# Early attention with values as the stationary operand, scaling on GpSimd, norms in pieces; q and k of the layers read from PSUM

## The edit

Early attention: the rotary sum of two products was formed by accumulating two transposes; GpSimd now adds the products, and each block is transposed once. The weights after the exponential are scaled by the inverse sum on GpSimd ahead of their transpose, rather than the output behind it on VectorE. The value product has the values stationary and two heads' transposed weights as 256 moving columns, so its result is already transposed. Scores and projections share three PSUM banks (two before), value and output products two (one before). Layer norms of merge and ending are cut into segments (moments, root, application), the ending of a sequence lies in the next one's attention, and the next sequence's first five segments lie beside the last five of the one before. The gathers of expert results are issued per sequence.

Layers: the ScalarE copy is dropped and both products read PSUM; a q or k bank comes free after the second product. The order of stages in a tick is changed on every engine.

```diff
-    if i and (i - 1) % 4 < 3:                                  # attention_tensor, rope part
+    if i >= 2 and (i - 2) % 4 < 3:
...
+        e.wait_ge(S.roped_pool, r + 1)
         for j in range(QUAD):
-            turn(e, turned[bank][:, j * P:(j + 1) * P], prod[r % 2][:, 0, j, :], stop=False)
-            ins = turn(e, turned[bank][:, j * P:(j + 1) * P], prod[r % 2][:, 1, j, :], start=False)
+            ins = turn(e, turned[bank][:, j * P:(j + 1) * P], prod[r % 2][:, 0, j, :])
...
-        for k in range(t + 1):                                 # per head
-            ins = mm(e, summed[:, 0:DH], prob2T[g % 2][:, k, :],
-                     v2[:, k, (h // 2) * DH:(h // 2 + 1) * DH], start=k == 0, stop=k == t)
+        for k in range(t + 1):                                 # per two heads
+            ins = mm(e, summed[bank][:, 0:2 * P], v2[:, k, g * DH:(g + 1) * DH], prob2T[u % 2][:, k, :, :],
+                     start=k == 0, stop=k == t)
...
-        for j in range(QUAD):
-            ins = turn(e, turned[bank][:, j * P:(j + 1) * P], o2[:, g * QUAD + j, :])
...
-    e.tensor_scalar(o2[:, h, :], summed[:, 0:DH], m[:, 3:4], None, ALU.mult).then_inc(S.norm2_dve, 1)
+    e.tensor_copy(o2T[:, 2 * g:2 * g + 2, :], summed[summed_at["pv", u][0]][:, 0:2 * P].rearrange(
+        "p (h q) -> p h q", h=2)).then_inc(S.o2T_dve, 1)
...
+        def attention_gpsimd(e, b):
...
+    e.tensor_tensor(w[:, 0, :, :], w[:, 0, :, :], w[:, 1, :, :], ALU.add).then_inc(S.roped_pool, 1)
...
+    e.tensor_scalar(prob2[g % 4][:, 0:n], prob2[g % 4][:, 0:n], soft2[g % 5][:, 3:4], None,
+                    ALU.mult).then_inc(S.norm2_pool, 1)
...
     for b in range(SEQS):                                      # early_turns
+        for seg in range(ROPE_SEGMENTS + STEPS):
+            if b == 0 or seg >= ROPE_SEGMENTS + STEPS - tail:
+                turns.append(("attention", b, seg))
+            if seg >= tail and b + 1 < SEQS:
+                turns.append(("attention", b + 1, seg - tail))
+            if b and seg in ENDING_AT:
+                turns.append(("ending", b - 1, ENDING_AT.index(seg)))
+            if b + 1 < SEQS and seg in MERGE_AT:
+                turns.append(("merge", b + 1, MERGE_AT.index(seg)))
...
-    return {"qk": (S.square_act, n + 1),                       # ring_freed
+    return {"qk": (S.cos_dve, n + 1),
...
-    e.activation(rot[k % 8][:, :, :], src, ACT.Copy).then_inc(S.raw_copied, 1)     # square
...
+    raw = ring[ring_at["qk", k][0]][:, :]                      # products
+    e.wait_ge(S.square_act, k + 1)
...
     e.tensor_tensor(sinp[k % 3][:, :, :].rearrange("p h (two d) -> p h two d", two=2),
-                    x[:, :, :].rearrange("p h (two d) -> p h two d", two=2)[:, :, ::-1, :],
+                    raw.rearrange("p (h two d) -> p h two d", two=2, d=half)[:, :, ::-1, :],
...
+    e.tensor_tensor(x[:, :, :], raw.rearrange("p (h d) -> p h d", d=DL),
+                    table[:, which, t, :].unsqueeze(1).to_broadcast([P, 8, DL]),
+                    ALU.mult).then_inc(S.cos_dve, 1)
...
     for X in range(LAST_TICK):                                 # TensorE, layers
-        at(probabilities, X - 3, 1)
         at(project_v, X, 0)
-        ending(finish, X, 0)
         at(project, X, 0)
         at(project_v, X, 1)
         at(project, X, 1)
+        ending(finish, X, 0)
+        at(weigh, X - 3, 1)
         at(rotate, X - 1, 0)
-        at(project, X, 2)
-        at(weigh, X - 3, 1)
         at(rotate, X - 1, 1)
         at(rotate, X - 1, 2)
+        at(rotate, X - 1, 3)
+        at(out, X - 3, 0)
+        at(project, X, 2)
         at(project, X, 3)
-        at(rotate, X - 1, 3)
         ending(finish, X, 1)
+        at(score, X - 1, 0)
         at(probabilities, X - 2, 0)
-        at(score, X - 1, 0)
-        at(out, X - 3, 0)
         ending(finish, X, 2)
         ending(finish, X, 3)
+        at(probabilities, X - 2, 1)
         at(out, X - 3, 1)
+        at(score, X - 1, 1)
         at(weigh, X - 2, 0)
-        at(score, X - 1, 1)
...
     for X in range(LAST_TICK):                                 # VectorE, layers
-        ending(finish, X, 0)
         at(products, X, 0)
         at(products, X, 1)
+        ending(finish, X, 0)
         at(divide, X - 3, 1)
+        ending(finish, X, 1)
         at(products, X, 2)
-        ending(finish, X, 1)
         at(products, X, 3)
         ending(finish, X, 2)
         ending(finish, X, 3)
+        at(soften, X - 1, 0)
         at(divide, X - 2, 0)
-        at(soften, X - 1, 0)
```

More of the change, by code:

```diff
@@ L80, in early_turns @@
     turns += [("merge", 0, seg) for seg in range(MERGE_SEGMENTS)]
+    tail = ROPE_SEGMENTS + TILES * HQ
     for b in range(SEQS):
[L82 to L85, removed]
+        for seg in range(ROPE_SEGMENTS + STEPS):
[7 more added lines that the diff above has]
+                turns.append(("merge", b + 1, MERGE_AT.index(seg)))
+    turns += [("ending", SEQS - 1, seg) for seg in range(ENDING_SEGMENTS)]
     return turns
 def early_users(turns):
-    proj, turned = [], []
+    proj, turned, scored, summed = [], [], [], []
     for part, b, seg in turns:
@@ L103, in early_users @@
                 turned.append(("x2T", b))
-        else:
[L105 to L113, removed]
+        elif part == "ending":
+            if seg == ENDING_SEGMENTS - 1:
+                turned.append(("x3T", b))
+        elif seg < ROPE_SEGMENTS:
+            if seg < 16:
+                scored.append(("qkv", b * 16 + seg))
+            if seg >= 2 and (seg - 2) % 4 < 3:
+                turned.append(("rope", b * 12 + (seg - 2) // 4 * 3 + (seg - 2) % 4))
+        else:
+            i = seg - ROPE_SEGMENTS
+            if i < TILES * HQ:
+                scored.append(("score", b * 32 + i))
+            if 3 <= i < TILES * HQ + 3:
+                turned.append(("prob2", b * 32 + i - 3))
+            if i >= 4 and i % 2:
+                summed.append(("pv", b * 16 + (i - 5) // 2))
+            if i > 4 and (i - 4) % HQ == 0:
+                summed.append(("wo", b * TILES + (i - 4) // HQ - 1))
+    return bank_turns(proj, 2), bank_turns(turned, 2), bank_turns(scored, 3), bank_turns(summed, 2)
 EARLY_SEMS = (
@@ L284, in build @@
         turns = early_turns()
-        proj_at, turned_at = early_users(turns)
+        proj_at, turned_at, scored_at, summed_at = early_users(turns)
         def early_freed(user):
@@ L703, in merge_tensor @@
             ins.then_inc(S.gate_b2_mm, 1)
-            yield
-            yield
-            yield
+            for _ in range(5):
+                yield
             bank, before = turned_at["x2T", b]
@@ L715, in merge_scalar @@
         def merge_scalar(e, b):
-            yield
-            yield
-            yield
+            for _ in range(6):
+                yield
             e.wait_ge(S.x2T_mm, b + 1)
@@ L772, in attention_tensor @@
                     ins.then_inc(S.rope2T_mm, 1)
                 yield
-            for i in range(TILES * HQ + 5):
+            for i in range(STEPS):
                 if i < TILES * HQ:
                     t, h = divmod(i, HQ)
-                    n, u = (t + 1) * P, b * 48 + 16 + i
+                    n = (t + 1) * P
+                    bank, before = scored_at["score", b * 32 + i]
+                    e.wait_ge(*early_freed(before))
                     if i == 0:
-                        e.wait_ge(S.rope2_dve, b * 12 + 12)
@@ L820, in attention_tensor @@
[L820 to L824, removed]
+                if i > 4 and (i - 4) % HQ == 0:
+                    u = b * TILES + (i - 4) // HQ - 1
+                    bank, before = summed_at["wo", u]
+                    e.wait_ge(*early_freed(before))
+                    e.wait_ge(S.o2T_dve, (u + 1) * HKV)
+                    if u == 0:
@@ L825, in attention_tensor, with attention_scalar @@
                         e.wait_ge(S.wo_in, 16)
                     for k in range(HQ):
-                        ins = mm(e, summed[:, 0:P], wo[:, k, :], o2T[:, k, :], start=k == 0, stop=k == HQ - 1)
+                        ins = mm(e, summed[bank][:, 0:P], wo[:, k, :], o2T[:, k, :], start=k == 0, stop=k == HQ - 1)
                     ins.then_inc(S.wo2_mm, 1)
                 yield
-            bank, before = turned_at["res2_tok", b]
-            e.wait_ge(*early_freed(before))
+        def attention_scalar(e, b):
+            for i in range(ROPE_SEGMENTS):
+                if i < 16 and i % 4 == 3:
+                    t = i // 4
+                    e.wait_ge(S.qkv2_mm, b * 16 + i + 1)
+                    if b and t == 0:
+                        e.wait_ge(S.pv2_mm, b * 16)
+                    e.activation(v2[:, t, :], scored[scored_at["qkv", b * 16 + i][0]][:, :], ACT.Copy).then_inc(
+                        S.v2_copied, 1)
+                if i >= 2 and (i - 2) % 4 < 3:
+                    t, c = divmod(i - 2, 4)
+                    r = b * 12 + t * 3 + c
+                    e.wait_ge(S.rope2T_mm, r + 1)
```

(131 more changed lines are left out.)

261 lines of the change are left out of this document (82 added, 179 removed).

## The computation

```python
# x: (4, 512, 128)
x = layernorm(x + L0_attn(x))                  # gated convolution and scan
x = layernorm(x + L0_ffn(x))                   # top-1 of 8 experts
x = layernorm(x + L1_attn(x))                  # "early attention"
x = layernorm(x + L1_ffn(x))                   # six "layers"

def L1_attn(x, Wq, Wk, Wv, Wo):                # 8 query heads, 4 key/value heads of 128
    q, k, v = heads(x @ Wq), heads(x @ Wk), heads(x @ Wv)
    q = q * cos + rotate_half(q) * sin         # the same for k
    s = causal(einsum('bhtd,bhsd->bhts', q, repeat(k, 2))) / sqrt(128)
    return merge(einsum('bhts,bhsd->bhtd', softmax(s), repeat(v, 2))) @ Wo

def L1_ffn(x, ...):                            # six times, 16 heads of 64, windows of 32
    for i in range(6):
        q, k, v = split(shift_tokens(x) @ Wqkv[i], 3)
        q, k = l2norm(q) * qs[i], l2norm(k) * ks[i]
        q = q * cos * scale + rotate_half(q) * sin * scale
        k = k * cos / scale + rotate_half(k) * sin / scale
        x = local_attention(q, k, v) @ Wo[i] + x
        xn = layernorm(shift_tokens(x)) * g[i] + bln[i]
        a, gate = split(xn @ W1[i] + b1[i], 2)
        x = a * gelu(gate) @ W2[i] + b2[i] + x
    return x
```

## Baseline

| what | value |
|---|---|
| median of three runs | 2563.88 us (2563.41 to 2565.93) |
| profiled execution, its own time | 2572.93 us |
| its span in the trace, granted clock | 2571.1 us, 0.946 |
| busy share of the span | PE 84%, DVE 78%, ACT 55%, POOL 39% |
| chain that ended last | PE 48%, DVE 28%, issue 14%, ACT 6%, POOL 2%, DMA 2% |
| 300 to 600 us (early attention), busy per 100 us | PE 81 to 84, DVE 50 to 52, ACT 37 to 40, POOL 0 |
| 1200 to 1300 us (layers), busy in 100 us | PE 91.5, DVE 95.4, ACT 65.2, POOL 51.0 |
| ACT's wait at L900 (copy of x3T) in 300 to 600 us | 28.4 us, 3 times, longest 9.5 |
| L1602 DVE sinp<-rot,table 128x512 x384 | 335.0 us, mean 872 ns |
| L1613 DVE rot<-rot,table 128x512 x384 | 337.9 us, mean 880 ns |
| L1609 DVE n<-sq x384 | 258.8 us, mean 674 ns |
| L1421 ACT rot<-ring 128x512 x384 | 233.1 us, mean 607 ns |
| L1546, L1539 POOL rot x384 each | means 1419 and 1091 ns |

### One profiled run, no edit

The page is one execution under the profiler, slowest core; times in us unless marked ns, Lnnn a source line. Parts: engine busy times, 40 slices in busy tenths (PEclk is TensorE's granted clock), DMA queues, the critical chain, the costliest instruction groups (busy, mean ns, idle before and its releaser), DMA issues.

```text
span 2571.1 us, 80906 instructions
## 1 busy us (share of the span) xinstructions
PE 2149.8 (84%) x33528; PEld 1368.1 (53%) x33528; DVE 2015.2 (78%) x4647; ACT 1407.9 (55%) x2717; POOL 1005.2 (39%) x881
## 2 busy tenths in 40 slices
PE   5466878778768988989998889989988999899885
PEld 2354656556545555555555555555555555555552
DVE  3503554545499999989999999999999998899983
ACT  3132434334455666656666665666666666676552
POOL 2212000000066555545555554555555555455440
PEclk8688999999889999999999999999999999999998
DMA  3063000000243343443334443353434433343320
GB/s 106 18 196 108 1 1 1 1 1 1 84 111 98 90 104 93 102 123 101 96 89 102 135 104 81 93 143 90 104 94 100 133 100 89 81 110 96 102 67 21
DMA packets 112651, 216.62 MB, mean 84 GB/s; under 512 B 12824, under 2 KB 25504, under 8 KB 111136
## 3 DMA queue, kind: packets, MB, share of 16 engines
q1 hardware_dynamic: 111264, 209.36, 30.3%
q0 software_dynamic: 1024, 2.10, 0.3%
HBM read 141.16 MB, written 57.68 MB: 77 GB/s over the span
## 4 chain that ended last, share of the span: by engine, by line
PE 48%; DVE 28%; issue 14%; ACT 6%; POOL 2%; DMA 2%; SPq 0%; DVEq 0%; POOLq 0%; ACTq 0%
PE ring L300 15%; PE ring L303 11%; PE slow L300 8%; PE av L300 8%; DVE sinp L1602 6%; DVE rot L1613 6%; PE sc L300 5%; DVE nw L446 2%; DVE soft L1583 2%; DVE n L1609 1%; DMA xf<-xT 1%; DVE stats L432 1%; DVE hT L1668 1%; DVE soft L930 1%; POOL rot L1546 1%
## 5 line engine op out<-in xcount | busy, mean ns | idle before, releaser
L1546 POOL TENSOR_TENSOR rot<-rot,sinp 128x512 f32<-128x512 f32 x384 | 544.8, 1419 | 583.0 <-DVE rot L1613 583.0
L300 PE MATMUL ring<-wl,xs 128*128 128x512 f32 x1152 | 577.7, 616 | 31.7 <-ACT sq L1424 24.5
L1539 POOL TENSOR_TENSOR rot<-rot,rn 128x512 f32<-128x512 f32 x384 | 406.8, 1091 | 271.4 <-DVE rn L466 271.4
L1602 DVE TENSOR_TENSOR sinp<-rot,table 128x512 f32<-128x512 f32 x384 | 335.0, 872 | 69.2 <-ACT rot L1421 69.2
L1613 DVE TENSOR_TENSOR rot<-rot,table 128x512 f32<-128x512 f32 x384 | 337.9, 880 | 0.0
L1421 ACT ACTIVATE rot<-ring 128x512 f32<-128x512 f32 x384 | 233.1, 607 | 171.8 <-PE ring L300 159.1
L300 PEld LDWEIGHTS ring<-wl,xs 128*128 128x128 f32 x1152 | 203.3, 198 | 177.0 <-issue 144.6
L1458 ACT ACTIVATE probT<-ring 128x512 f32<-128x512 f32 x192 | 117.8, 613 | 277.2 <-PE ring L303 277.2
L303 PEld LDWEIGHTS ring<-ident,rot 128*128 128x128 f32 x1536 | 183.4, 145 | 156.8 <-issue 97.5
L303 PE MATMUL ring<-ident,rot 128*128 128x128 f32 x1536 | 229.1, 284 | 39.0 <-POOL rot L1539 37.6
L1609 DVE TENSOR_REDUCE n<-sq 128x8 f32<-128x512 f32 x384 | 258.8, 674 | 0.0
(11 more groups left out here) (190 smaller groups left out, 3637.3 us busy)
## 6 DMA issues: line engine op xcount, KB each, us to landing
vw<-vd SPq DMA_DIRECT2D x384, 260.0 KB, 4.6
vd<-va SPq DMA_DIRECT2D x96, 520.0 KB, 3.0
wl<-in_wl SPq DMA_DIRECT2D x6, 2624.0 KB, 9.6
wb<-in_w SPq DMA_DIRECT2D x48, 256.0 KB, 3.4
xs<-xT SPq DMA_DIRECT2D x24, 128.0 KB, 5.4
xf<-xT SPq DMA_DIRECT2D x24, 128.0 KB, 2.2
xs<-xT SPq DMA_DIRECT2D x24, 127.8 KB, 5.5
xf<-xT SPq DMA_DIRECT2D x24, 127.8 KB, 2.5
```

What stands on the lines that cost most here:

```text
L300: return e.matmul(out, lhsT, rhs, start=start, stop=stop, skip_group_check=True)
L1539: e.tensor_tensor(x[:, :, :], x[:, :, :], rn[n % 3][:, PARTS[i] * 8:(PARTS[i] + 1) * 8].unsqueeze(2).to_broadcast([P, 8, DL]), ALU.mult).t ...
L1546: e.tensor_tensor(rot[k % 8][:, :, :], rot[k % 8][:, :, :], sinp[k % 3][:, :, :], ALU.add).then_inc(S.rot_pool, 1)
L1602: e.tensor_tensor(sinp[k % 3][:, :, :].rearrange("p h (two d) -> p h two d", two=2), x[:, :, :].rearrange("p h (two d) -> p h two d", two= ...
```

## Measured

Run time went down by 4.2%.

The changed kernel takes 2459.62 us, median of four runs (2458.20 to 2463.01), against 2564.9 us of the kernel before beside it: a ratio of 0.9577, with a 95% interval of 0.9555 to 0.9600, or 105 us less. The forecast was 2374 us, between 2270 and 2480. The profiled execution's span is 2457.7 us at a mean granted clock of 0.947.

What follows compares the result with a forecast made beforehand. The prediction took VectorE, busy 94%, to bound the layers, and a mostly TensorE chain with serial waits the early attention. 2564 less 110 (attention) and 80 (layers) gives 2374 us, between 2270 and 2480.

Steps and rivals of the forecast that it cites:

- Both mechanisms: Two added terms: early attention about 27 us per sequence, 110 us in all; layers 80 us net.
- Attention, less work for TensorE: Early attention: halved rope transposes save 6 us per sequence; wider value matmuls and 32 vanished output transposes together some 6 us.
- Attention, norms laid beside other work: Early attention: cutting both norms into pieces beside other segments recovers most serial waits, perhaps 14 us per sequence.
- Attention, scaling on an idle GpSimd hidden by a further step of lag: Early attention: scaling moves to idle GpSimd; an extra step of lag and a third score bank should hide it.
- Layers, cheaper products: Layers: two VectorE products of 872 and 880 ns become 688 with a PSUM source, 143 us at most over 384 times.
- VectorE bounds them: Layers: VectorE is busy 94% and sets their time; ScalarE, losing 384 copies of 607 ns, isn't binding.
- 80 us net: Layers: at most 143 us off the products, against q or k banks held through two products with three ring banks.
- a way to the other side: Layers: held banks make TensorE and VectorE take turns, 2.5 us on 96 ticks, 240 us, near 2610 us; slower 0.09.

## Afterwards

### Why the prediction was right on the side and long on the gain

The kernel became faster by 105 us where 190 were forecast. The time lies inside the stated range, near its slow end. Both mechanisms were there; both sizes were too large. The main cause, stated outright, by the traces: the early attention is 75 us shorter, by 49 us of TensorE's work and 27 us of its waiting, where 110 were forecast (its terms add to 26 us per sequence, 104 in all); the layers are 40 us shorter, as what is left of 183 us of VectorE's busy time, 149 of them in the two products, where 80 were forecast.

**Attention, less work for TensorE (forecast 12 us per sequence): right.** Halved rope transposes save 5.2 us per sequence, value products (103.2 to 85.6 us over four) 4.4, the output transposes that vanished 4.4 (their busy time in one sequence before): 14, of which 12 are left in TensorE's whole busy time. The price of a value product was wrong, though: each such float32 product stands in the trace as two instructions, so 80 products were 160 rows of the count and took 0.32 us each, not 0.14. Twice the columns took 0.53 us. Only the total came out near.

**Attention, norms laid beside other work (forecast 14 us per sequence, 56 in all): the mechanism right, the size not.** With only the turns put back as they were, the kernel took 35 us more than the changed one. So the pieces and the overlap are worth 35 us, not 56. The forecast took for loss what was partly overlapped: of the 8.8 us of the chain from the expert-bias matmuls to the normalised tokens, TensorE itself was idle for 3.7, and the 9.5 us at a sequence's end were ScalarE's wait, where TensorE was idle for 5.1. All waits of TensorE for normalised tokens came to 31.5 us over the four sequences before. The last sequence also has no next one to lie beside, so its ending still costs 5.1 us.

**Attention, scaling on an idle GpSimd hidden by a further step of lag: failed.** TensorE waits 19.4 us for scaled weights and 15.7 us for rope sums, so 35 us of new waits stand against the old ones removed, and idle time fell by 27 us only. GpSimd is slower at the work (1.56 us to scale 512 columns, where VectorE takes 0.49), but the lag hid most of that. It did not hide that GpSimd is no longer idle: the change also issues the gathers of expert results there, four in a row ahead of a scaling, and 12.2 of the 19.4 us are the three waits behind them. With the scaling alone moved to VectorE the wait was 7.0 us, about what the others came to on GpSimd, and the kernel took 11 us less. Moving the gathers and leaving the scaling was not tried, and the rope sum on GpSimd (1.27 us each) was not undone by itself.

**Layers, cheaper products: right in kind and size.** The products fell from 872 and 880 ns to 684 and 681, 149 us in all. Medians were alike (691 and 681 ns for the first), maxima were 1716 and 693. What vanished are collisions with GpSimd: each of the 174 long ones among the second products before overlaps a GpSimd instruction and none of the 210 short ones does, while now 273 overlap one and all are short. GpSimd's rotary sum fell too, from 1419 to 1272 ns. The Trainium skill, "SBUF — State Buffer", section "Who interferes with whom", states that a VectorE instruction with two SBUF inputs contends with a GpSimd instruction that reads SBUF, and that one with at most one SBUF input, outside the two-port modes, doesn't; this trace agrees, with the maxima of 1716 and 693 ns.

**Layers, "VectorE bounds them" and 80 us net (143 us off the products, less what the held banks cost): the step that failed.** VectorE was 93% busy, but TensorE 90%, right behind it. The four combinations of the two edits (where the products read, and the order of stages in a tick), by the length of the layer stage in each trace:

| layer stage, us | old order | new order |
|---|---|---|
| ScalarE copy, products from SBUF | 1871.8 (the kernel before) | 1941.6 |
| products from PSUM, bank held longer | 2014.5 | 1831.6 (the changed kernel) |

Reading PSUM in the old order costs 143 us: TensorE waits 213 us of 1500 for the second product to free a bank. The new order cuts that to 69 us, but by itself it costs 70 us. Reading PSUM within the new order then saves 110, and 40 are left. Why the new order costs 70 us with the copy was not settled. The 80 that I set down was one number for large effects of opposite sign, and only the products were priced; that the net came out with the right sign and at half the size was fortune. I had named a way to the other side: held banks, 2.5 us per tick, 2610 us. With the order of stages alone put back as it was, the kernel took 2643 us in spite of the attention's gain, 1.9 us per tick more than the changed kernel: the mechanism was real, and the order of stages, which I had read but not priced, is what kept it off.

**What sets the layers now.** With half of each value projection left out, TensorE was busy 66 us less and the kernel took 37 us less; with half of the columns left out of VectorE's sums of squares, VectorE was busy 86 us less and the kernel took 24 us less. VectorE's idle time in 1500 us rose from 105 to 221 us: ahead of the first product it waited 57 us for ScalarE's copy before and 113 us for ScalarE's square after, and 54.6 us now go to waits for the dense part's products from TensorE. So the two engines hand the path to each other within a tick. Whether the held banks or the order as such make up most of these waits was not tried.

### What to carry to other kernels

Reading PSUM directly spares two engines work but lengthens the time that a bank is held; with few banks, price the hold and the order of stages together, since here either change alone lost 70 to 143 us and both together won 40. When the bounding engine is 93% busy and the next one 90%, the second one soon limits: here 183 us taken from the first, with the order of stages changed for it, gave 40. A stretch of the chain, or another engine's wait, is not what the bounding engine loses: here its own idle time in them was 3.7 of 8.8 and 5.1 of 9.5 us. Before moving work to an idle engine, see what else is put into its queue: here four gathers ahead of the scaling made 12.2 of 19.4 us of waits, and the engine's slower pace stayed mostly hidden behind the lag.

### What the runs showed of the hardware that was not expected

GpSimd needed 1563 ns to scale 512 float32 columns by one value per partition and 602 ns for 128 columns, VectorE 487 and 294 ns.

The issue of a gather occupies GpSimd for 0.94 to 1.02 us, and four in a row hold the scaling behind them for 4.8 us (363.54 to 368.35). In the second sequence's steps of the changed kernel, GpSimd (start, us, what), the last two of the four:

```profile
366.12 0.95 POOL L779 DMA_INDIRECT yg<-sorted_y,slot  x1 [0.30 <-issue]
367.37 0.94 POOL L779 DMA_INDIRECT yg<-sorted_y,slot  x1 [0.30 <-issue]
368.35 3.73 POOL L967 TENSOR_SCALAR prob<-prob,soft 128x256 f32<-128x256 f32 x4
```

and TensorE behind it:

```profile
369.44 0.41 PE L323 MATMUL ring<-ident,prob 128*128 128x128 f32 x2 [3.68 <-POOL prob L967]
...
370.75 3.41 PE L320 MATMUL sc<-o2T,wo 128*128 128x128 f32 x16
...
404.12 1.95 PE L320 MATMUL sc<-o2T,wo 128*128 128x128 f32 x16
```

The output product, 16 instructions, took 3.41 us there and 1.95 us at 404.12 us. The granted clock (third column from the end) of the two stretches:

```profile
369.00:375.00 6.00, 5.56 (x29) 5.07 (x30) 1.25 (x5) 1.68 (x6) 3.00 (x4) 0.72 0.04 11
400.00:412.00 12.00, 12.00 (x67) 8.59 (x65) 6.12 (x19) 6.50 (x17) 7.02 (x5) 1.00 0.00 0
```

It was 0.72 behind an idle time of 3.68 us, a mean of the two levels 1.2 and 2.4 GHz, and 1.00 where TensorE had no idle time. So a wait of TensorE here cost more than its own length: the work behind it took 1.7 times as long. With the scaling on VectorE, without these waits, the same 1674 instructions of the attention took 331.0 us in place of 337.9.
